# A block-sparse plus dense layer on eight cores: weights become the stationary operand, and the order of the start changes

## The edit

- In the main product the weights (128x128) are now the stationary operand and 512 tokens are the moving one; before, a 128x128 tile of `XN` was stationary and 512 weight columns moved. An output tile is 128 output features by 512 tokens, and there are again 128 of them, each with 32 matmuls and one of low rank.
- `XN` is laid out in four groups of 512 tokens, so that a moving operand is one run with a step of two bf16 elements (4 bytes); the pairs of bf16 lie interleaved as before.
- A strip of 128 outputs needs four weight pieces, each used for all four token groups. Flags of blocks are made from 8 masks at a time, not 16. The first four output tiles advance together.
- The bias is per partition, and is added in VectorE's evacuation; GpSimd's 128 additions are gone.
- Five token tiles (20 pieces) of x are loaded ahead of the Wq/Wk pieces, which before were interleaved with x; the staircase of q/k then takes these five tiles piece by piece.
- 24 and 16 matmuls of 256 columns on the constant matrix are put behind the statistics of tiles 2 and 3; nobody reads what they write.
- Nine residual buffers instead of seven, and more of `XN` is lent as staging while x comes in.

```diff
-XN viewed as "p (t j k) -> p t j k", t=NT, j=NJ            # 16 tiles of 128 tokens
+XN viewed as "p (g j k) -> p g j k", g=4, j=NJ             # 4 groups of 512 tokens

-            def main(j, u, two):
-
-                ti = j % NT
-                return t.matmul(bank(j % 7), xn[:, ti, u % NJ, two, :],
-                                wc[:, u % RING, two, :],
-                                start=(u % NJ == 0 and two == 0), stop=False)
+            def main(j, v):
+
+                u = 4 * (j // 4) + v
+                if j % 4 == 0:
+                    t.wait_ge(S["v_mix"], u + 1)
+                for jj in range(4):
+                    for two in range(2):
+                        at = (u % RING) * 1024 + two * 512 + jj * 128
+                        mm = t.matmul(out_bank(j), WR.ap()[:, at:at + 128],
+                                      xn[:, j % 4, 4 * v + jj, two, :],
+                                      start=(v == 0 and jj == 0 and two == 0), stop=False)
+                if j % 4 == 3:
+                    mm.then_inc(S["p_free"], 1)

             def gen_h(gi, part):
-                    mm = t.matmul(h_bank(gi).rearrange("p (t k) -> p t k", t=4), wh[:, q, :],
-                                  xn[:, 4 * gi:4 * gi + 4, q // 2, q % 2, :],
+                    mm = t.matmul(h_bank(gi), wh[:, q, :], xn[:, gi, q // 2, q % 2, :],
                                   start=(q == 0), stop=(q == 31))

             def join_stats(r):
                 t.matmul(st_ps(r), qm_sb.ap(), stt(r), start=True, stop=True)\
                     .then_inc(S["p_m"], 1)
+                for _ in range(WARM_BEHIND.get(r, 0)):         # {2: 24, 3: 16}
+                    t.matmul(bank(5)[:, 0:256], qm_sb.ap().bitcast(BF16)[:, 0:128],
+                             qm_sb.ap().bitcast(BF16), start=True, stop=True)

-            for u in range(14):                                # seven output tiles together
-                t.wait_ge(S["v_mix"], u + 1)
-                for two in range(2):
-                    for j in range(FIRST):
-                        main(j, u, two)
-                if u == 3:
-                    turn_w(0)
-                if u == 10:
-                    turn_w(1)
+            for v in range(4):                                 # four output tiles together
+                for j in range(4):
+                    if v == 0:
+                        t.wait_ge(S["v_post"], j + 12)
+                    main(j, v)
+                    if (v, j) == (0, 3):
+                        turn_w(0)
+                    if (v, j) == (1, 1):
+                        turn_w(1)
+                    if (v, j) == (3, 1):
+                        blocks(1)

             (GpSimd)
-            qk_load(0)
-            g.wait_ge(S["st%d" % SLOT["x", 5]], 16)
-            for i in range(1, 3):
-                qk_load(i)
-            g.wait_ge(S["st%d" % SLOT["x", 3]], 16)
-            for i in range(3, 5):
-                qk_load(i)
+            for r in range(3):
+                squares(r)
+                normalise(r)
+            g.wait_ge(S["st%d" % SLOT["x", 16]], 16)
+            for i in range(3):
+                qk_load(i)
...
-                g.tensor_tensor(xres(j), xres(j), bias_c(c), op=ALU.add)\
-                    .then_inc(S["g_xb"], 1)

             def evac(j):
                 v.wait_ge(S["p_acc"], j + 1)
-                v.wait_ge(S["g_xb"], j + 1)
-                v.tensor_tensor(xres(j), bank(j % 7), xres(j), op=ALU.add)\
-                    .then_inc(S["v_ev"], 1)
+                v.wait_ge(S["xr%d" % (j % NXR)], 16 * (j // NXR + 1))
+                v.scalar_tensor_tensor(xres(j), out_bank(j), bias_of(j // 4), xres(j),
+                                       op0=ALU.add, op1=ALU.add).then_inc(S["v_ev"], 1)

+def masks_at(u):                                               # masks loaded and summed before piece u
+    if u < 4:
+        return range(0)
+    first = FIRST_MASKS if u == 4 else u + MASK_LEAD           # 8, u + 12
+    return range(first, min(u + MASK_LEAD + 1, NU))
```

More of the change, by code:

```diff
@@ L20 @@
 NSUB = 64
-NCH = 8
 NJ = 16
+NS = 32
+NU = 4 * NS
+NOUT = 4 * NS
+NHALF = NU // 8
 NSTG = 6
-NXR = 7
+NXS = 2
+NLENT = 24
 NXR2 = 4
-NLENT = 16
+NXR = 9
 RING = 20
@@ L29 @@
 ISQ32 = float(1.0 / np.sqrt(32.0))
[L30 to L37, removed]
+FIRST_MASKS = 8
+MASK_LEAD = 12
+MIX_LEAD = 8
+EVAC_LAG = 4
+AHEAD = 5
+MASKS_BEHIND = [0, 0, 0, 0, 0, 0, 0, 1, 1, 1, 1, 1, 1, 1, 1, 0]
+HELD_BACK = {20: "qw4", 24: "hw0"}
+HALVED = 2
+SUMS_IN = [0, 0, 0, 0, 0, 0, 0, 0, 1, 1, 1, 1, 1, 1, 1, 1]
 ON_POOL = [2, 3, 2, 3, 3, 3, 3, 3, 3, 3, 3, 2, 3, 3, 3, 2]
 ON_ACT = [2, 2, 2, 2, 2, 2, 2, 2, 2, 1, 2, 2, 2, 2, 2, 1]
[L40 to L44, removed]
+STAIR = [(ti, p, p + 1) for p in range(4) for ti in range(4)] + [(4, 0, 4)] + [(ti, p, p + 1) for p in range(4, 8) for ti in range(5)]
+JOINED_BEFORE = {(0, 0): [0, 1, 2, 3], (0, 2): [4], (0, 6): [5], (6, 3): [7], (7, 2): [8], (8, 3): [9], (9, 2): [10], (10, 2): [11], (11, 2): [12], (12, 2): [13], (13, 1): [14], (14, 0): [15]}
+WARM_BEHIND = {2: 24, 3: 16}
+JOINED_BEFORE_H = {2: [6]}
+H_PARTS_BEHIND = [0, 0, 0, 0, 0, 4, 0, 0, 1, 1, 1, 1, 1, 1, 0, 0]
+Q_BEHIND = {5: [0, 1, 2, 3, 4], 8: [5], 9: [6], 10: [7], 11: [8], 12: [9], 13: [10], 14: [11]}
+V_STEP = [6, 6, 6, 6, 6, 9, 10, 11, 12, 13, 14, 15]
 def stats_done(ti):
@@ L74, in applied, with lent_group, put @@
     return "a_app", 4 * ti - before + k - ON_POOL[ti] + 1
-def lent_tile(slot):
-    return NT - 1 - (slot - NSTG) // 2
+def lent_group(slot):
+    return 1 + (slot - NSTG - NXS) // 8
+def masks_at(u):
[3 more added lines that the diff above has]
+    return range(first, min(u + MASK_LEAD + 1, NU))
 def staging_plan():
     slot_of, use_of, wait_for = {}, {}, {}
-    last = [(-1 - i, None) for i in range(NSTG + NLENT)][::-1]
-    uses = [0] * (NSTG + NLENT)
+    slots = NSTG + NXS + NLENT
+    last = [(-1 - i, None) for i in range(slots)][::-1]
+    uses = [0] * slots
     count = 0
-    def put(piece, sem, value, tile=NT):
+    def put(piece, sem, value, tile=None):
         nonlocal count
-        open_to = [b for b in range(NSTG + NLENT) if b < NSTG or tile < lent_tile(b)
-                   or (piece[0] == "x" and tile == lent_tile(b))]
+        open_to = list(range(NSTG))
+        if tile is not None:
+            open_to += list(range(NSTG, NSTG + NXS))
+            open_to += [b for b in range(NSTG + NXS, slots) if tile < 4 * lent_group(b)
+                        or (piece[0] == "x" and tile == 4 * lent_group(b))]
         b = min(open_to, key=lambda i: last[i][0])
@@ L105, in staging_plan, with in_own_group, blocks_behind @@
         for _ in range(MASKS_BEHIND[ti]):
-            put(("m", 0, m), "v_mask", m + 1, ti)
+            put(("m", m), "v_mask", m + 1, ti)
             m += 1
[L108 to L117, removed]
+    for u in range(NU):
+        for m in masks_at(u):
+            put(("m", m), "v_mask", m + 1)
+        put(("w", u), "v_mix", u + 1)
+        put(("W", u), "v_mix", u + 1)
     return slot_of, use_of, wait_for
 SLOT, USE, FREED = staging_plan()
-def in_own_tile(r):
+def in_own_group(r):
     return [s for s in range(4 * r, 4 * r + 4)
[L126 to L148, removed]
+            if SLOT["x", s] >= NSTG + NXS and 4 * lent_group(SLOT["x", s]) == r]
+def blocks_behind(j):
+    h, rest = divmod(j + 12, 8)
+    return h if rest == 0 and 2 <= h < NHALF else None
 def build_nc():
@@ L259, in build_nc, with bme, ms, block_ps @@
     junk = WH.ap()[:, 1024:2048]
-    def bme(c):
-        return BME.ap()[:, (c % 2) * 256:(c % 2) * 256 + 256]
+    def bme(h):
+        return BME.ap()[:, (h % 4) * 128:(h % 4) * 128 + 128]
+    def ms(h):
+        return MS.ap()[:, (h % 2) * 128:(h % 2) * 128 + 128]
+    def block_ps(h):
+        return bank(7)[:, 256 + (h % 2) * 128:256 + (h % 2) * 128 + 128]
+    def out_bank(j):
+        return bank((j + 1) % 7)
     es = ExitStack()
@@ L266, in build_nc @@
     for name in (
-        ["c_qm", "c_ld"] + ["st%d" % i for i in range(NSTG + NLENT)]
+        ["c_qm", "c_ld"] + ["st%d" % i for i in range(NSTG + NXS + NLENT)]
         + ["qw%d" % i for i in range(8)] + ["hw%d" % i for i in range(2)]
         + ["xr%d" % i for i in range(NXR)] + ["ot%d" % i for i in range(NXR)]
-        + ["bi0", "bi1", "bt0", "bt1"]
+        + ["bt0", "bt1"]
         + ["v_bs", "v_bn", "v_x", "v_var", "v_rc", "v_rs", "v_pr", "v_post", "v_mask", "v_bme",
@@ L302, in _ @@
                     sync.dma_start(idb_sb.ap(), idb_d).then_inc(S["c_ld"], 16)
+                    sync.dma_start(BIAS.ap()[:, 0:2 * NS], bias_d).then_inc(S["c_ld"], 16)
                 for _ in range(MASKS_BEHIND[ti]):
-                    load(("m", 0, m), mask_d[0, m].bitcast(F32))
+                    load(("m", m), mask_d[m].bitcast(F32))
                     m += 1
[L306 to L315, removed]
+            for u in range(NU):
+                for m in masks_at(u):
```

(152 more changed lines are left out.)

194 lines of the change are left out of this document (88 added, 106 removed).

## The program it belongs to

```python
xn = (x - mean(x)) / sqrt(var(x) + 1e-5)                      # layernorm, per token
on = mask.reshape(128, 32, 128, 32).sum(axis=(1, 3)) > 0      # 32x32 blocks that are on
w  = weight * on (per block)
attn = xn @ w.T + bias                                        # [2048, 4096] @ [4096, 4096]
q, k = xn @ Wq.T, xn @ Wk.T                                   # 8 experts x 32 each
g    = softmax(sum(q * k, per expert) / sqrt(32))             # 8 gates per token
h    = xn @ A.T                                               # 8 experts x rank 16
ffn  = xn @ W.T + b + (g * h) @ Bm
out  = x + attn + ffn
```

## Where the time went without the edit

| | before |
|---|---|
| device time, median of 3 runs | 1138.18 us (1137.77 to 1139.48) |
| profiled execution, span of the slowest core (core 3) | 1135.1 us |
| spans of the eight cores | 1125.4 to 1135.1 us |
| TensorE busy / weight load busy | 1071.8 us (94%) / 483.3 us (43%) |
| VectorE / GpSimd / ScalarE busy | 696.0 / 270.3 / 106.4 us |
| moved by DMA | 313.59 MB, mean 276 GB/s |
| main matmuls, line 775 | 4096, busy 909.3 us |
| q/k matmuls, line 727; h matmuls, line 745 | 512, busy 124.5 us; 128, busy 30.3 us |

### Profiler output for the unedited kernel

One profiled execution on the slowest core, in us unless ns is written; L12 is line 12 of the kernel. 1 busy time (PEld: TensorE's weight loads), 2 busy tenths in 40 slices (PEclk: granted clock), 3 DMA queues, 4 the chain that ended last, 5 costly groups with the idle time before them and its releaser, 6 DMA issues.

```text
span 1135.1 us, 14864 instructions; the slowest of 8 cores (1125.4 to 1135.1 us)
## 1 busy us (share of the span) xinstructions
PE 1071.8 (94%) x4920; PEld 483.3 (43%) x4920; DVE 696.0 (61%) x773; ACT 106.4 (9%) x196; POOL 270.3 (24%) x248
## 2 busy tenths in 40 slices
PE   0579999989999999999999999999999999999998
PEld 0234444434444444444444444444444444444443
DVE  2366987877777558655865586548654865485001
ACT  3465671000000000000000000000000000000000
POOL 2245441030222121212221122121221221222110
PEclk9879999999999999999999999999999999999999
DMA  9999769999999989997999799978997999885222
GB/s 239 240 292 330 259 203 275 280 291 324 327 318 332 314 285 305 297 338 269 295 307 340 260 299 319 330 258 296 308 324 281 286 323 309 292 285 197 74 74 74
DMA packets 106267, 313.59 MB, mean 276 GB/s; under 512 B 12112, under 2 KB 13264, under 8 KB 106192
## 3 DMA queue, kind: packets, MB, share of 16 engines
q1 hardware_dynamic: 64800, 234.98, 62.5%
q10 hardware_dynamic: 37008, 67.19, 17.2%
q0 software_dynamic: 4384, 10.49, 5.8%
HBM read 285.34 MB, written 33.55 MB: 281 GB/s over the span
## 4 chain that ended last, share of the span: by engine, by line
PE 73%; DMA 14%; DVE 6%; issue 3%; POOL 2%; ACT 1%; SPq 0%; DVEq 0%; ACTq 0%; POOLq 0%
PE PS L775 67%; DMA STG<-wf 6%; DMA STG<-mask 3%; PE PS L727 3%; PE PS L785 2%; DVE STG L590 2%; POOL R L343 1%; DMA XN<-xs 1%; DMA STG<-xs 1%; DMA WR<-wqk 1%; DVE WR L603 1%; DVE MS L573 1%; DVE XN L548 1%; DMA STG<-wa 1%; PE PS L745 0%
## 5 line engine op out<-in xcount | busy, mean ns | idle before, releaser
L775 PE MATMUL PS<-WR,XN 128*128 128x512 bf16 x4096 | 909.3, 379 | 9.1 <-DVE WR L603 6.6
L775 PEld LDWEIGHTS PS<-WR,XN 128*128 128x128 bf16 x4096 | 400.5, 98 | 494.6 <-issue 15.8
L603 DVE TENSOR_TENSOR WR<-STG 128x1024 bf16<-128x1024 f32 x128 | 185.8, 1451 | 37.3 <-DMA STG<-wf 25.4
L413 POOL TENSOR_TENSOR XR<-XR,R 128x512 f32<-128x512 f32 x74 | 106.4, 1455 | 364.8 <-DMA XR<-xr 364.8
L590 DVE TENSOR_TENSOR STG<-STG,BME 128x1024 f32<-128x1024 f32 x128 | 172.1, 1345 | 21.3 <-DMA STG<-wa 20.0
L573 DVE TENSOR_REDUCE MS<-STG 128x16 bf16<-128x1024 int32 (+1 forms) x122 | 144.9, 1208 | 58.2 <-DMA STG<-mask 57.7
L413 POOL TENSOR_TENSOR R<-R 128x512 f32<-128x512 f32 x54 | 80.6, 1493 | 272.9 <-DMA R<-xr 272.9
L610 DVE TENSOR_TENSOR XR<-PS,XR 128x512 f32<-128x512 f32 x74 | 50.9, 689 | 146.3 <-PE PS L785 146.0
L727 PE MATMUL PS<-WR,XN 128*128 128x512 bf16 x512 | 124.5, 403 | 13.3 <-DVE XN L548 11.8
L610 DVE TENSOR_TENSOR R<-PS,R 128x512 f32<-128x512 f32 x54 | 37.1, 687 | 97.5 <-PE PS L785 97.5
L727 PEld LDWEIGHTS PS<-WR,XN 128*128 128x128 bf16 x512 | 52.6, 105 | 78.0 <-issue 27.2
(11 more groups left out here) (53 smaller groups left out, 235.4 us busy)
## 6 DMA issues: line engine op xcount, KB each, us to landing
STG<-wa SPq DMA_DIRECT2D x128, 512.0 KB, 7.3
STG<-wf SPq DMA_DIRECT2D x128, 512.0 KB, 8.6
STG<-mask SPq DMA_DIRECT2D x122, 512.0 KB, 11.2
XN<-xs SPq DMA_DIRECT2D x38, 512.0 KB, 15.3
XR<-xr ACTq DMA_DIRECT2D x74, 256.0 KB, 8.7
out<-XR ACTq DMA_DIRECT2D x74, 256.0 KB, 7.4
R<-xr ACTq DMA_DIRECT2D x54, 256.0 KB, 7.7
out<-R ACTq DMA_DIRECT2D x54, 256.0 KB, 7.0
```

Source lines behind the costliest of these rows:

```text
L413: g.tensor_tensor(xres(j), xres(j), bias_c(c), op=ALU.add)\
L603: v.tensor_tensor(WR.ap()[:, (u % RING) * 1024:(u % RING + 1) * 1024], stage(("w", c, j)), stage(("W", c, j)), op=ALU.add)\
L775: return t.matmul(bank(j % 7), xn[:, ti, u % NJ, two, :], wc[:, u % RING, two, :], start=(u % NJ == 0 and two == 0), stop=False)
```

## On the chip

Slower: a run takes 5.9% more time than it did.

| | before | after |
|---|---|---|
| device time, median | 1137.97 us (1137.17 to 1139.48) | 1205.07 us (1204.35 to 1206.81) |
| ratio, 95% interval | | 1.0591 [1.0576, 1.0606], slower by 67 us |
| span of the slowest core | 1135.1 us | 1205.3 us |
| first main matmul, slowest core (mean of the eight) | 202.8 us (201.4) | 223.5 us (218.4) |
| one output tile (32 main matmuls, one of low rank) from 600 us on | 7.12 us | 7.44 us |

The time is outside the range of the prediction. From the page after the change: engines, then groups with busy time, mean of one, and idle time before them.

What follows compares the result with a forecast made beforehand. TensorE was taken to bound the kernel. From 1138 us, 4 us for the staircase lead, 4 us for an earlier main product and 1 us at its beginning came off: 1129 us, range 1112 to 1172.

Steps and rivals of the forecast that it cites:

- At an unchanged pace the main product keeps its 911 us: Main product: 4,096 main and 128 low-rank matmuls with 512 columns stay, so its time was to stay 911 us.
- the breaks between the four separate tiles of h's operand: h matmuls: held the likelier cause of 226 against 215 ns, going away in the new layout; no chance given.
- 15 to 25 matmuls ahead at 87 us, worth 4 us: Start: x and Wq/Wk loaded by about 75 us, five staircase tiles done at about 87 us; gain 4 us.
- The main product begins 8 us sooner: Before the main product: 4 us from the staircase lead, 4 us from fewer h matmuls left and 8-mask first flags.
- The beginning of the main product waits some 8 us for 13 MB, much as before: First main tiles: nine masks and four weight pieces within 33 us at 326 GB/s; net gain 1 us.
- GpSimd's bias additions and the work of VectorE are off the path: Main product: removing GpSimd's bias additions and shortening VectorE's work was to gain nothing, as TensorE bounds the kernel.
- strongest way to the other side: Main matmuls: XN's 4-byte moving step costs 11 ns each, 45 us, giving 1174 us; slower overall had chance 0.33.

## Looking back

### Why the prediction was wrong

The main cause of the 67 us is the pace of the main matmuls. With weights stationary, the moving operand is `XN`, and its 512 elements lie with a step of two bf16, since two features are interleaved in each 32-bit word. Such a matmul takes 226 ns where one with a packed moving operand takes 216: 0.32 us per output tile, 41 us in 128 tiles. With the moving operand read packed and everything else as changed, the pace was 7.12 us per tile again and the kernel took 1.0263 times the time of the kernel before, not 1.0591; with a step of two put into the moving weights of the kernel before, the pace went to 7.46 us and the ratio to 1.0300. In the kernel before the same interleaved `XN` was the stationary operand, where its step cost nothing that shows: a weight load took 98 ns, and 96 ns with packed weights, beside a matmul of 216.

Point by point:

- **At an unchanged pace the main product keeps its 911 us: wrong by 41 us, and this is the step that failed.** The prediction had seen the h matmuls, which already moved `XN` with that step, run at 226 ns against 215 for the q/k ones, and had priced this at 45 us if the step was the cause. It then held the breaks between the four separate tiles of h's operand for the likelier cause, which would go away, and put the term at nothing. In the new layout the operand is one run without breaks, and the pace is 226 ns all the same; the h matmuls themselves, now without breaks too, still take 3.78 us for 16. The rows of the old trace offered two causes and held nothing between them; the odds were a guess, and the point estimate took only the cheaper cause. The range, to 1172 us, even ended short of the 1174 us that the prediction gave for the other.
- **15 to 25 matmuls ahead at 87 us, worth 4 us: the lead came, the gain did not.** On the slowest cores 156 q/k matmuls had been issued by 87 us against 127, a lead of 29. At 142 us the changed kernel was 20 behind (349 and 369, with those of h). The x pieces behind the first five tiles were held back until Wq/Wk and A had come: the load queue waited 34.1 and 20.2 us for them (before: 32.3 us in all), and between 57 and 85 us the kernel moved 171 GB/s at a DMA share of 0.84, where the kernel before moved 291 at 0.99. The tiles behind the five came later: the last x piece of the seventh tile landed at 94.9 us and not at 84.0 us. That the lead was lost to this is read from the trace, and wasn't tested by itself.
- **The main product begins 8 us sooner: wrong, it begins 17.0 us later in the mean (20.7 us on the slowest core).** From 95 to 223 us TensorE waited 17.1 us for transposed tiles and 4.5 us for statistics and for ScalarE; before, from 95 us to its first main matmul at 203 us, 1.4 us in all. With the order of the start put back (and the 40 small matmuls out) the kernel took 4.5 us less, and its main product began 4.5 us sooner. The larger part is one that the prediction didn't name. While x comes in, the part of `XN` that isn't filled yet is lent as staging, places in which loads land. With `XN` in groups of 512 tokens it can be lent only by groups of four tiles, so that there are 16 places at tile 8 and 8 from tile 12 on, where the kernel before had 20 at tile 8, 12 at tile 12 and 6 at tile 15. This staging (with the first four residual loads moved behind it) put into the kernel before moved the beginning by 9.7 us, from 201.4 to 211.1 us, and the median span of cores 4 to 7 from 1133.7 to 1144.7 us. Some 3 us stay open.
- **The beginning of the main product waits some 8 us for 13 MB, much as before: too small.** The nine masks and four weight pieces that the prediction names are 17 loads of 512 KB (a weight piece is two), 8.9 MB; what makes them 13 MB isn't said, and 13 MB at 326 GB/s in 33 us leave 7 us. Measured from 223 to 270 us, the time of the first four output tiles: 15.0 MB at 320 GB/s, in 47 us and not 33. TensorE waited 14.1 us for the gates and 5.5 us for masks, against 9.2 us before in the like stretch; with all else, low clock included (0.76 from 227 to 255 us), the beginning of the main product lost 8.5 us more than before. It was called a transfer limit, and is one: with the gates moved ahead of the masks on VectorE, the 14.1 us wait turned into 13.4 us for masks and 6.2 us for weights and the ratio stayed, 1.0585. What the prediction left out is that the transfers came to this point with a backlog: the DMA share had been 0.44 to 0.54 from 142 to 227 us, where the kernel before had 0.62 to 0.96, and the nine masks were issued from 220.1 us on, where the kernel before had issued all 16 masks of its first 512 columns by 179 us. No run took the backlog away by itself.
- **GpSimd's bias additions and the work of VectorE are off the path: right.** GpSimd's busy time fell from 270 to 72 us and VectorE's from 696 to 659 us, and from 330 us on TensorE had waited 2.3 us in all before and doesn't wait after.
- **The 40 small matmuls** weren't given a term of their own, and have none: without them the ratio was 1.0604 [1.0581, 1.0627]. They quickened the first 32 q/k matmuls from 9.93 to 7.6 us, and TensorE then waited for weights.

The prediction's strongest way to the other side, 1174 us if the step of the moving operand has a cost, came true in its mechanism. The measured time lies 31 us above even that, by the later start and the longer waits at the beginning of the main product.

### What to carry to other kernels

Before exchanging stationary and moving operands, look at how each lies in SBUF: interleaved pairs were free as the stationary operand and cost 10 ns of 216 on every matmul as the moving one. Where a row of the old trace already shows the form that the change makes common (here the 128 matmuls of h), its pace is to be taken as it stands until a run has parted the causes. And a layout is also a plan of what can be lent: a coarser one left fewer staging places at the time when the DMA engines had to run ahead, and that cost some 10 us before the first main matmul. A lead in one stage is worth only what the next stages keep of it: the 29 matmuls of lead at 87 us were lost by 142 us.

### What the runs showed of the hardware that I had not expected

- A moving operand of 512 bf16 elements with a step of two elements (4 bytes) runs at 226 ns per matmul and a packed one at 216, in two kernels, from two buffers, with tokens moving and with weights moving. The Trainium skill, page "SBUF — State Buffer", section "Door 1: The DMA port swizzle", tells of 16-byte lines within which a stride is free, up to 8 bf16 elements. By that rule this step of two would cost nothing. These runs measured 4.7% (10 of 216 ns), and the measurement decides. The packed pace agrees with the formula that the Trainium skill, page "TensorE: Matmul & The Clock Gate", section "Back-to-back issue gap", gives for an isolated gap between matmuls at 2.4 GHz: 512 / 2.4 + 2.5 = 216 ns. For a stream of weight loads and matmuls that section gives about 131 ns at 512 columns; the 4,096 pairs of these kernels ran at 216 ns or slower, and the measurement decides.
- VectorE's operations on two SBUF tiles became faster when GpSimd's bias additions went, with the same operands and shapes: mean 1225 ns and not 1451 for `WR<-STG`, 1219 and not 1345 for the masked weights. In the steady stretch (330 to 1090 us) before:

```profile
L603 DVE TENSOR_TENSOR WR<-STG 128x1024 bf16<-128x1024 f32 x103 | 152.3, 1478 | 27.8 <-DMA STG<-wf 18.6 <-DVE STG L590 0.9
...
L573 DVE TENSOR_REDUCE MS<-STG 128x16 bf16<-128x1024 int32 x96 | 114.6, 1215 | 50.3 <-DMA STG<-mask 50.0
```

  and after:

```profile
L595 DVE TENSOR_TENSOR WR<-STG 128x1024 bf16<-128x1024 f32 x105 | 128.7, 1225 | 36.2 <-DMA STG<-wf 27.3 <-DVE STG L579 0.9
...
L563 DVE TENSOR_REDUCE MS<-STG 128x16 bf16<-128x1024 int32 x97 | 117.4, 1211 | 1.5 <-DMA STG<-mask 1.2
```

  The sums, which read one tile, kept their 1211 to 1215 ns. In the stretch before, 43 of the 103 additions into `WR` overlapped one of GpSimd's bias additions, and these took 1832 ns in mean; the other 60 took 1225 ns. For the masked weights it is 1474 ns (41) and 1216 ns (61), and for the sums 1215 ns with or without overlap. The Trainium skill, page "SBUF — State Buffer", section "Who interferes with whom", says that a VectorE instruction with two SBUF inputs contends with a GpSimd instruction that reads SBUF; these rows agree with it. Here it cost next to nothing, as TensorE waited 2.3 us in all for VectorE in that stretch.
